# Two matrix transforms as three rounded products each, with mixing outputs and evictions regrouped

## Chip, cores and metric

The kernel runs on one core of a Trainium2 chip, in one launch. The metric is the device time of that launch in microseconds (us). TensorE, VectorE, ScalarE and GpSimd compute; all DMAs are issued from SP's queue.

## What is computed

For each of 16 images of 96 channels of 128x128 pixels, the input is normalised over groups of channels and then goes through three branches of 32 channels whose outputs are concatenated and convolved again. All is float32. Cut to what matters here:

```python
x_0, x_05, x_1 = (x[:, :C0], x[:, C0:C - C0], x[:, C - C0:])
x_0 = _group_conv(x_0, conv0_w[None] * Y0[..., None, None], conv0_b, 1)          # 3x3, 32 channels
Fre = _frft2d(x_05, _frft_mat(H, alpha), _frft_mat(W, alpha))                    # F x F per channel
Mix = _group_conv(concat([Fre.real, Fre.imag]), conv05_w * Y, conv05_b, 0)       # 1x1 mixing
IFRFT = jnp.abs(_frft2d(Fre_out, inverse, inverse)) / (H * W)
mix = _group_conv(concat([fre.real, fre.imag]), conv1_w * Y1, conv1_b, 0)        # of rfft2(x_1)
x_1 = jnp.fft.irfft2(complex(mix[:, :C0], mix[:, C0:]))
out = conv2(concat([x_0, IFRFT, x_1]))                                           # 3x3, 96 channels
```

The angle alpha and the gates Y, Y0, Y1 come from the channel means of each image. The kernel uses that the transforms and the channel mixing commute: per channel it computes a complex product of the channel's image with one matrix pair G from both sides (the fractional branch) and a Hilbert-type product with a transposed image (the Fourier branch). These planes are stored to DRAM, mixed over channels later, and the magnitude is taken there.

## The kernel before, in words

The work goes in steps t from -36 to 511. Step t handles two things: strip t (4 rows of 128 pixels; 32 strips an image, image n = t // 32) and, 36 channels ahead, the transforms of one channel (f = t + 36, 32 channels an image). Steps below 0 have transforms alone; strips from 476 on have none beside them.

*Transforms of a channel* (lines 705 to 735). SP loads raw channels in pairs into two slots (`load_raw`, issued in step f - 38, after the channel before last has been used). `transforms_in` (L705): `ps_t` gets the raw channel times G, 256 columns (real, imaginary). ScalarE's `keep_t` (L964) copies it to `tsb`. One step later `transforms_out` (L720) multiplies the two halves of `tsb` by G again, two products of 256 columns summed in `ps_y`. `transposes` and `conjugates_out` (L714, L729) do the other branch through `ps_ht` and `ps_h`, with a copy by VectorE (`transposed`, L1354). ScalarE's `planes_out` (L980) evicts `ps_y` and `ps_h`; SP stores the five planes. All PSUM tiles here are single, so each product waits until the one before has been evicted. G itself is made once per image and copied to `gmats` by VectorE (`copy_g`, L1280).

*Strip* (L737, `first_conv_and_mixes`). Six products of 256 columns (three taps by two row parities) give the first convolution on the column tiles 0 and 1 of `ps_c0`. Beside them on column tiles 2 and 3 run the mixes: the frequency branch's real part (512 columns, `ps_mix` tile 2), the Fourier branch (512 columns, `ps_mix` tile 3) and the imaginary part in two halves (`ps_c0` tiles 2 and 3). ScalarE then runs, in this order: `raise_half` for the last convolution, `first_rows` (even rows of the first convolution, L992), `squares` (three instructions, L954), `fft_strip` (L970), `planes_out`, `keep_t`, `magnitudes` (square root, L975), `normalise` for strip t + 2 (L936). GpSimd adds the squares (L1091) between `squares` and `magnitudes`, then does `combine` (L1048) or `finish` (L1057) of an output block in six of eight steps. VectorE runs: `fold_half` (L1298), the odd rows of the first convolution (L1373), a piece of statistics of the image after next (L1122), `transposed`, set-up pieces of the next image, and `windows` (L1326), which waits for all evictions of the strip and writes the six transformed rows for the second convolution.

*Second convolution* (L770, `product`). For every batch of 8 strips TensorE does 18 units of 12 products of 256 columns on four column tiles, two or three units in a step, into two PSUM banks in turn; each bank must have been folded before it is used again.

Each engine runs its list in the order of `step(t)`; semaphores (`done`, `before`) tie them. Before strip t + 1 TensorE waits for the evictions of strip t.

Of the kernel before, what the change touches and what calls it, by code (L numbers as in the profile page):

```python
# [13 lines left out]
C = 96  # L14
# [111 lines left out]
def build(nc, x, out, cs):  # L126
# [15 lines left out]
    with ExitStack() as ctx:  # L142
# [53 lines left out]
        gmats = [sb(f"gmat{i}", [N, 3, N]) for i in range(2)]  # L196
        tsb = sb("tsb", [N, 2, N])
# [35 lines left out]
        sq = carve(2, PX)  # L233
# [9 lines left out]
        for name, width in (("gm", 1), ("chm", 1), ("gmc", 1), ("var", 1), ("cst", 6), ("l1", 1),  # L243
# [39 lines left out]
        t_ps, t_sb = sem("t_ps"), sem("t_sb")  # L283
# [3 lines left out]
        x0_sb, c0_ps, c0_sb = sem("x0_sb"), sem("c0_ps"), sem("c0_sb")  # L287
        mix_ps, sq_sb, sum_sb = sem("mix_ps"), sem("sq_sb"), sem("sum_sb")
# [6 lines left out]
        g_sb = sem("g_sb")  # L295
# [7 lines left out]
        credits = [(s, 1) for s in (t_ps, t_sb, ht_ps, ht_sb, y_ps, y_sb,  # L303
                                    h_ps, h_sb, x0_sb, c0_ps, c0_sb, mix_ps, sq_sb, sum_sb, abs_sb,
                                    fft_sb, c0a_sb, dif_sb, low_sb, c2_ps, e_sb, last_sb,
                                    tab_sb, el_sb, g_ps, g_sb, row_ps, row_sb,
# [349 lines left out]
        def _(pe):  # L656
# [80 lines left out]
            def first_conv_and_mixes(n, s, g, k):  # L737
# [7 lines left out]
                for evicted in (c0_sb, c0a_sb, sq_sb, fft_sb):  # L745
                    pe.wait_ge(evicted, before(b))

                def conv_tap(dw):
# [4 lines left out]

                conv_tap(0)
                mm(ps_mix[2 * G:3 * G, :], cur_freq[n % 2][0:C + NP, 0:G], mixin[slot][0:C + NP, 0, px],  # L755
                   start=True, stop=True)
                mm(ps_mix[3 * G:4 * G, :], cur_fft[n % 2][:, :], mixin[slot][:, 1, px],  # L757
                   start=True, stop=(s > 0))
                conv_tap(1)
                conv_tap(2).then_inc(c0_ps, 1)  # L760
                for half in range(2):
                    part = slice(px.start + half * 2 * N, px.start + (half + 1) * 2 * N)
# [748 lines left out]
```

## Time and profile before

| | |
|---|---|
| time before, median of 3 runs (lowest to highest) | 3599.26 us (3596.09 to 3599.58) |
| the profiled execution: time, span | 3600.22 us, 3598.2 us |
| TensorE busy, share of the span | 3474.1 us, 97% |
| VectorE, ScalarE, GpSimd busy | 2979.8 (83%), 2689.6 (75%), 1388.9 us (39%) |
| mean granted TensorE clock | 0.992 |
| DMA | 857.58 MB, mean 238 GB/s |

The span goes from the first to the last instruction of the profiled execution. A float32 matmul shows as two records of PE, each with a weight load (PEld) of its own; records are pipelined, so the distance between starts tells more than a record's length. L711 means line 711 of the kernel before. In the names, `arena` holds most working tiles.

### The profile page before, as it was taken

The numbers are of one execution on the slowest core, as the hardware profiler recorded it, in microseconds if no ns is written. First come the engines' busy times: TensorE is split into PE (matmuls) and PEld (weight loads), VectorE is DVE, ScalarE is ACT, GpSimd is POOL, SyncE is SP. The second block draws the span as 40 slices with busy tenths as digits, with TensorE's granted clock in tenths as the row PEclk, the third lists the DMA queues.
The fourth block names the chain that finished last, engine by engine and source line by source line (L and its number), as shares of the span: only waits on it lengthen the run. The fifth ranks groups of instructions, "written<-read, shape, count | busy, mean of one in ns | idle before, by whom it ended". The sixth has DMA issues, their size and how long they took to land. (4 is left out here: it accounts for less than half of the span.)

```text
span 3598.2 us, 121464 instructions
## 1 busy us (share of the span) xinstructions
PE 3474.1 (97%) x44972; PEld 2226.2 (62%) x44972; DVE 2979.8 (83%) x8746; ACT 2689.6 (75%) x5850; POOL 1388.9 (39%) x904
## 2 busy tenths in 40 slices
PE   5899999999999999999999999999999999999877
PEld 3666666666666666666666666666666666666444
DVE  5588888898888989888898888888888898877776
ACT  2688777787877778787787878778787787877664
POOL 1033434334333444334344343434344343344444
PEclk9999999999999999999999999999999999999989
DMA  7899999999898999999999898999989999889654
GB/s 222 238 262 239 254 239 256 241 260 251 231 269 230 252 262 241 253 242 257 234 264 253 234 268 225 258 248 249 260 233 257 236 255 259 212 216 234 168 156 115
DMA packets 797754, 857.58 MB, mean 238 GB/s; under 512 B 63590, under 2 KB 661300, under 8 KB 797172
## 3 DMA queue, kind: packets, MB, share of 16 engines
q1 hardware_dynamic: 797172, 849.82, 89.0%
q8 instruction: 366, 6.00, 0.7%
q14 instruction: 216, 1.77, 0.2%
HBM read 576.81 MB, written 272.76 MB: 236 GB/s over the span
## 5 line engine op out<-in xcount | busy, mean ns | idle before, releaser
L780 PE MATMUL bank<-tb,u 96*32 96x256 f32 x27648 | 1611.2, 382 | 37.3 <-DVE arena L1316 37.0
L1091 POOL TENSOR_TENSOR arena<-arena 32x512 f32<-32x512 f32 x512 | 672.4, 1313 | 2138.3 <-ACT arena L960 2129.2
L780 PEld LDWEIGHTS bank<-tb,u 96*32 96x32 f32 x27648 | 854.6, 110 | 640.1 <-issue 91.2
L750 PE MATMUL bank<-arena,cur_w 128*32 128x256 f32 x6144 | 761.1, 382 | 31.5 <-ACT arena L950 14.1
L995 ACT ACTIVATE dr<-bank,b0c 32x256 f32<-32x256 f32 x512 | 237.0, 463 | 643.6 <-PE bank L750 638.9
L1334 DVE SCALAR_TENSOR_TENSOR arena<-dr 96x256 f32<-96x256 f32 x513 | 442.1, 862 | 285.4 <-ACT dr L977 280.5
L750 PEld LDWEIGHTS bank<-arena,cur_w 128*32 128x32 f32 x6144 | 361.4, 110 | 321.6 <-issue 37.1
L725 PE MATMUL bank<-gmat,tsb 128*128 128x256 f32 x2048 | 528.4, 381 | 4.8 <-ACT arena L986 4.3
L757 PE MATMUL bank<-arena,cur_fft 128*32 128x512 f32 x1024 | 532.2, 601 | 0.0
L755 PE MATMUL bank<-arena,cur_freq 101*32 101x512 f32 x1024 | 532.1, 601 | 0.0
L1063 POOL TENSOR_TENSOR arena<-arena 128x1024 f32<-128x1024 f32 (+1 forms) x193 | 457.9, 2373 | 15.1
L725 PEld LDWEIGHTS bank<-gmat,tsb 128*128 128x128 f32 x2048 | 387.0, 190 | 61.5 <-ACT tsb L968 10.0
L960 ACT ACTIVATE arena<-bank 32x256 f32<-32x256 f32 x1024 | 378.3, 369 | 5.9
L711 PE MATMUL bank<-gmat,arena 128*128 128x256 f32 x1024 | 355.7, 429 | 4.0 <-DMA arena<-in_x 2.8
L972 ACT ACTIVATE dr<-bank,cur_bf 32x512 f32<-32x512 f32 x512 | 348.1, 680 | 12.9
L977 ACT ACTIVATE dr<-arena 32x512 f32<-32x512 f32 x512 | 323.1, 631 | 42.3 <-POOL arena L1091 30.9
L1358 DVE COPY arena<-bank 128x128 f32<-128x128 f32 x512 | 149.4, 292 | 217.1 <-PE bank L735 205.6
L1344 DVE TENSOR_TENSOR arena<-dr 96x384 f32<-96x384 f32 (+1 forms) x513 | 313.6, 611 | 0.0
L763 PE MATMUL bank<-arena,cur_freq 101*32 101x256 f32 x2048 | 311.3, 382 | 0.0
L958 ACT ACTIVATE arena<-bank 32x512 f32<-32x512 f32 x512 | 301.7, 589 | 12.6
L950 ACT ACTIVATE arena<-arena,cur_rb 128x256 f32<-128x256 f32 x480 | 289.1, 602 | 12.5
L711 PEld LDWEIGHTS bank<-gmat,arena 128*128 128x128 f32 x1024 | 155.5, 188 | 200.1 <-issue 192.5
(153 smaller groups left out, 5506.3 us busy)
## 6 DMA issues: line engine op xcount, KB each, us to landing
planes<-arena SPq DMA_DIRECT2D x512, 320.0 KB, 4.3
arena<-planes SPq DMA_DIRECT2D x256, 384.0 KB
stat_raw<-in_x SPq DMA_DIRECT2D x182, 512.0 KB, 5.6
arena<-in_x SPq DMA_DIRECT2D x704, 128.0 KB, 4.6
arena<-in_x SPq DMA_DIRECT2D x176, 384.0 KB, 4.9
out<-arena SPq DMA_DIRECT2D x176, 384.0 KB, 4.2
arena<-in_x SPq DMA_DIRECT2D x256, 256.0 KB, 4.9
arena<-planes SPq DMA_DIRECT2D x256, 256.0 KB
```

The costliest lines, as they stand in the source:

```text
L711: mm(ps_t[:, 0:2 * N], raw[pair_slot(c)][:, 0, c % 2, :], gmats[m % 2][:, 1:3, :], start=True, stop=True).then_inc(t_ps, 1)
L725: last = mm(ps_y[:, 0:2 * N], tsb[:, part, :], gmats[m % 2][:, 1 - part:3 - part, :], start=(part == 0), stop=(part == 1))
L750: last = mm(ps_c0[odd * G:(odd + 1) * G, 0:2 * N], cur_w0[n % 2][:, dw, odd, :], here[:, :, dw:dw + N], start=(dw == 0), stop=(dw == 2))
L755: mm(ps_mix[2 * G:3 * G, :], cur_freq[n % 2][0:C + NP, 0:G], mixin[slot][0:C + NP, 0, px], start=True, stop=True)
L757: mm(ps_mix[3 * G:4 * G, :], cur_fft[n % 2][:, :], mixin[slot][:, 1, px], start=True, stop=(s > 0))
L780: last = mm(bank[j * G:(j + 1) * G, w * 2 * N:(w + 1) * 2 * N], u2[:, m, dw, third * G:(third + 1) * G], tb[:, g % 2, m, 2 * quarter:2 * q ...
L960: op = act.activation(sq[G:2 * G, 1, half * 2 * N:(half + 1) * 2 * N], ps_c0[(2 + half) * G:(3 + half) * G, 0:2 * N], ACT.Square)
L972: act.activation(dr[2 * G:3 * G, k * ROWS:(k + 1) * ROWS, :], strip(ps_mix[3 * G:4 * G, :]), ACT.Identity, bias=cur_bf[n % 2][2 * G:3 * G, ...
L977: act.activation(dr[G:2 * G, k * ROWS:(k + 1) * ROWS, :], strip(sq[G:2 * G, 0, :]), ACT.Sqrt).then_inc(abs_sb, 1)
L1063: pool.tensor_tensor(ost[slot].rearrange("p a b c -> p b a c")[cut], out4[slot][cut], xres[slot].rearrange("p a b c -> p b a c")[cut], ALU ...
L1091: pool.tensor_tensor(sq[G:2 * G, 0, :], sq[G:2 * G, 0, :], sq[G:2 * G, 1, :], ALU.add).then_inc(sum_sb, 1)
L1334: stt(low[0:C], span(was, 2), -4.0, span(was + 2, 2), ALU.mult, ALU.add).then_inc(low_sb, 1)
```

## The change

The two products with G are done in the type float32r. Each operand is split in a high part, rounded to that type, and a low part, what the rounding left; of the four partial products three are computed (high x high, high x low, low x high), as separate matmuls summed in PSUM. G is split by VectorE in `copy_g`, once per image. The raw channel is split by GpSimd (`split`, a copy and a subtraction), one step ahead. The intermediate is split by ScalarE (`keep_t` writes the high part) and VectorE (`low_t` subtracts it from `ps_t`), and the signal `tl_sb` of `low_t` takes the place of `t_sb`.

The mixing outputs are regrouped: the frequency branch's real and imaginary parts, each as two halves on column tiles 2 and 3, lie side by side in `ps_mix` and have a signal of their own (`freq_ps`); the Fourier branch goes to `ps_c0` in two halves. ScalarE squares both parts in one instruction, before the first convolution's evictions, of which it now does both (VectorE's L1373 goes); `fft_strip` and `magnitudes` become two halves each. GpSimd's sum is 64x256 where it was 32x512, followed by `split`, then `combine` or `finish`. Semaphores are renamed to fit, and `gmats` and `tsb` become `ghi`, `glo`, `thi`, `tlo`, `xhi`, `xlo`. Cut to its core:

```diff
             def transforms_in(m, c):
-                pe.wait_ge(raw_in[pair_slot(c)], pair_use(m, c) * 32)
-                pe.wait_ge(t_sb, before(f))
-                mm(ps_t[:, 0:2 * N], raw[pair_slot(c)][:, 0, c % 2, :], gmats[m % 2][:, 1:3, :],
-                   start=True, stop=True).then_inc(t_ps, 1)
+                pe.wait_ge(xs_sb, done(f))
+                pe.wait_ge(tl_sb, before(f))
+                mm(ps_t[:, 0:2 * N], xhi[:, :], ghi[m % 2][:, 1:3, :], start=True, stop=False)
+                mm(ps_t[:, 0:2 * N], xhi[:, :], glo[m % 2][:, 1:3, :], start=False, stop=False)
+                mm(ps_t[:, 0:2 * N], xlo[:, :], ghi[m % 2][:, 1:3, :], start=False, stop=True)\
+                    .then_inc(t_ps, 1)
...
             def transforms_out(m, c):
-                pe.wait_ge(t_sb, done(f))
+                pe.wait_ge(tl_sb, done(f))
...
                 for part in range(2):
-                    last = mm(ps_y[:, 0:2 * N], tsb[:, part, :], gmats[m % 2][:, 1 - part:3 - part, :],
-                              start=(part == 0), stop=(part == 1))
+                    high, low_part = (g[m % 2][:, 1 - part:3 - part, :] for g in (ghi, glo))
+                    mm(ps_y[:, 0:2 * N], thi[:, part, :], high, start=(part == 0), stop=False)
+                    mm(ps_y[:, 0:2 * N], thi[:, part, :], low_part, start=False, stop=False)
+                    last = mm(ps_y[:, 0:2 * N], tlo[:, part, :], high, start=False, stop=(part == 1))
...
+                def freq(part):
+                    for half in range(2):
+                        last = mm(ps_mix[(2 + half) * G:(3 + half) * G, part * 2 * N:(part + 1) * 2 * N],
+                                  cur_freq[n % 2][0:C + NP, part * G:(part + 1) * G],
+                                  mixin[slot][0:C + NP, 0, mixed(half)], start=True, stop=True)
+                    return last
+
                 conv_tap(0)
-                mm(ps_mix[2 * G:3 * G, :], cur_freq[n % 2][0:C + NP, 0:G], mixin[slot][0:C + NP, 0, px],
-                   start=True, stop=True)
-                mm(ps_mix[3 * G:4 * G, :], cur_fft[n % 2][:, :], mixin[slot][:, 1, px],
-                   start=True, stop=(s > 0))
+                freq(0)
                 conv_tap(1)
+                freq(1).then_inc(freq_ps, 1)
                 conv_tap(2).then_inc(c0_ps, 1)
                 for half in range(2):
-                    last = mm(ps_c0[(2 + half) * G:(3 + half) * G, 0:2 * N], cur_freq[n % 2][0:C + NP, G:2 * G],
-                              mixin[slot][0:C + NP, 0, part], start=True, stop=True)
+                    last = mm(ps_c0[(2 + half) * G:(3 + half) * G, 0:2 * N], cur_fft[n % 2][:, :],
+                              mixin[slot][:, 1, mixed(half)], start=True, stop=(s > 0 or half == 1))
...
             def squares(b):
-                act.wait_ge(mix_ps, done(b))
+                act.wait_ge(freq_ps, done(b))
...
-                act.activation(sq[G:2 * G, 0, :], ps_mix[2 * G:3 * G, :], ACT.Square)
-                for half in range(2):
-                    op = act.activation(sq[G:2 * G, 1, half * 2 * N:(half + 1) * 2 * N],
-                                        ps_c0[(2 + half) * G:(3 + half) * G, 0:2 * N], ACT.Square)
+                act.activation(sq[2 * G:4 * G, :, :], ps_mix[2 * G:4 * G, :].rearrange("p (a b) -> p a b", a=2),
+                               ACT.Square).then_inc(sq_sb, 1)
...
+                    squares(t)
                     first_rows(t, k)
-                    squares(t)
                     fft_strip(n, t, k)
...
+            def split(m, c):
+                f, image = m * S + c, raw[pair_slot(c)][:, 0, c % 2, :]
+                pool.wait_ge(raw_in[pair_slot(c)], pair_use(m, c) * 32)
+                pool.wait_ge(t_ps, before(f))
+                pool.wait_ge(xs_sb, before(f))
+                pool.tensor_copy(xhi[:, :], image).then_inc(xh_sb, 1)
+                pool.wait_ge(xh_sb, done(f))
+                pool.tensor_tensor(xlo[:, :], image, xhi[:, :].bitcast(F32),
+                                   ALU.subtract).then_inc(xs_sb, 1)
...
+            def low_t(m, c):
+                f = m * S + c
+                dve.wait_ge(th_sb, done(f))
+                tt(tlo[:, :, :], ps_t[:, 0:2 * N].rearrange("p (a b) -> p a b", a=2),
+                   thi[:, :, :].bitcast(F32), ALU.subtract).then_inc(tl_sb, 1)
...
-                    ts(dr[0:G, k * ROWS + 1:(k + 1) * ROWS:2, :], strip(ps_c0[G:2 * G, 0:2 * N]),
-                       b0c[G:2 * G, 0:1], None, ALU.add).then_inc(c0_sb, 1)
...
+                if tin is not None and t < 0:
+                    low_t(*tin)
                 if tin is not None:
                     transposed(*tin)
+                if tin is not None and t >= 0:
+                    low_t(*tin)
```

## Rows read from the trace of the kernel before

**Rows 1.** The page: busy time, share of the span and instructions of each engine.
```profile
PE 3474.1 (97%) x44972; PEld 2226.2 (62%) x44972; DVE 2979.8 (83%) x8746; ACT 2689.6 (75%) x5850; POOL 1388.9 (39%) x904
```

**Rows 2.** One image by windows: length, PE, PEld, DVE, ACT, POOL; then line 995 alone.
```profile
1214.85:1429.70 214.85, 214.81 (x2812) 137.58 (x2804) 185.34 (x546) 167.76 (x367) 86.05 (x57) 1.00 0.94 249
...
1214.85:1429.70 214.85, 14.83 (x32) 1.00 0.94 249
```

**Rows 3.** Timeline of one step, TensorE: start us, us, engine, line.
```profile
1803.42 0.70 PE L711 MATMUL bank<-gmat,arena 128*128 128x256 f32 x2
...
1803.96 1.03 PE L725 MATMUL bank<-gmat,tsb 128*128 128x256 f32 x4
...
1804.83 0.27 PE L718 MATMUL bank<-mats,arena 128*128 128x128 f32 x1
...
1804.93 0.39 PE L733 MATMUL bank<-mats,arena 128*128 128x128 f32 x2
...
1805.16 0.39 PE L734 MATMUL bank<-mats,arena 128*128 128x128 f32 x2
...
1809.61 0.70 PE L711 MATMUL bank<-gmat,arena 128*128 128x256 f32 x2
```

**Rows 4.** Groups by line and form: busy us, mean ns, then idle before.
```profile
L958 ACT ACTIVATE arena<-bank 32x512 f32<-32x512 f32 x512 | 301.7, 589 | 12.6
...
L960 ACT ACTIVATE arena<-bank 32x256 f32<-32x256 f32 x1024 | 378.3, 369 | 5.9
...
L972 ACT ACTIVATE dr<-bank,cur_bf 32x512 f32<-32x512 f32 x512 | 348.1, 680 | 12.9
...
L977 ACT ACTIVATE dr<-arena 32x512 f32<-32x512 f32 x512 | 323.1, 631 | 42.3 <-POOL arena L1091 30.9
...
L1373 DVE TENSOR_SCALAR dr<-bank,b0c 32x256 f32<-32x256 f32 x512 | 243.2, 475 | 38.6 <-PE bank L750 22.8
...
L1315 DVE TENSOR_TENSOR arena<-bank,arena 128x256 f32<-128x256 f32 x384 | 158.0, 411 | 14.6 <-ACT arena L918 7.0 <-ACT arena L921 6.3
...
L1091 POOL TENSOR_TENSOR arena<-arena 32x512 f32<-32x512 f32 x512 | 672.4, 1313 | 2138.3 <-ACT arena L960 2129.2 <-DVE arena L1320 9.1
...
L1063 POOL TENSOR_TENSOR arena<-arena 128x1024 f32<-128x1024 f32 x192 | 456.6, 2378 | 15.1
```

**Rows 5.** Timeline around `keep_t` and the next `transforms_in`, two steps.
```profile
1806.65 0.39 ACT L968 ACTIVATE tsb<-bank 128x256 f32<-128x256 f32 x1
...
1841.19 0.28 DVE L1360 COPY arena<-bank 128x127 f32<-128x127 f32 x1
...
1842.86 0.70 PE L711 MATMUL bank<-gmat,arena 128*128 128x256 f32 x2
```

**Rows 6.** Start: timeline of the raw channels, and their DMA issues on the page.
```profile
97.48 0.59 PE L711 MATMUL bank<-gmat,arena 128*128 128x256 f32 x2
...
99.79 1.16 SPq L483 DMA_DIRECT2D arena<-in_x  x2
...
104.60 0.59 PE L711 MATMUL bank<-gmat,arena 128*128 128x256 f32 x2
...
arena<-in_x SPq DMA_DIRECT2D x256, 256.0 KB, 4.9
```

**Rows 7.** End: window of 8 strips, a wait, and the timeline of one loop.
```profile
3448.16:3499.45 51.29, 39.46 (x596) 22.72 (x592) 39.46 (x89) 31.91 (x66) 21.66 (x14) 0.90 0.59 156
...
PE bank L780 <- DVE arena L1316: 8.1, 3, 4.2
...
3483.83 0.40 PE L750 MATMUL bank<-arena,cur_w 128*32 128x256 f32 x2
...
3488.51 0.63 ACT L977 ACTIVATE dr<-arena 32x512 f32<-32x512 f32 x1 [0.73 <-POOL arena L1091]
...
3488.56 2.37 POOL L1063 TENSOR_TENSOR arena<-arena 128x1024 f32<-128x1024 f32 x1
...
3489.18 2.03 DVE L1334 SCALAR_TENSOR_TENSOR arena<-dr 96x256 f32<-96x256 f32 x1 [2.48 <-ACT dr L977]
```

More of the change, by code:

```diff
@@ L195, in build @@
         el = sb("el", [N, 2, N])
-        gmats = [sb(f"gmat{i}", [N, 3, N]) for i in range(2)]
-        tsb = sb("tsb", [N, 2, N])
+        ghi = [sb(f"ghi{i}", [N, 3, N], F32R) for i in range(2)]
+        glo = [sb(f"glo{i}", [N, 3, N], F32R) for i in range(2)]
+        xhi, xlo = sb("xhi", [N, N], F32R), sb("xlo", [N, N], F32R)
+        thi, tlo = sb("thi", [N, 2, N], F32R), sb("tlo", [N, 2, N], F32R)
         prow = sb("prow", [2, 2, 3, N])
@@ L967, in keep_t @@
                 act.wait_ge(y_ps, before(f))
-                act.activation(tsb[:, :, :], ps_t[:, 0:2 * N], ACT.Copy).then_inc(t_sb, 1)
+                act.activation(thi[:, :, :], ps_t[:, 0:2 * N], ACT.Copy).then_inc(th_sb, 1)
             def fft_strip(n, b, k):
                 act.wait_ge(win_sb, window_free(b))
-                act.activation(dr[2 * G:3 * G, k * ROWS:(k + 1) * ROWS, :], strip(ps_mix[3 * G:4 * G, :]),
-                               ACT.Identity, bias=cur_bf[n % 2][2 * G:3 * G, 0:1]).then_inc(fft_sb, 1)
+                act.wait_ge(mix_ps, done(b))
+                for half in range(2):
+                    row = k * ROWS + 2 * half
+                    op = act.activation(dr[2 * G:3 * G, row:row + 2, :],
+                                        strip(ps_c0[(2 + half) * G:(3 + half) * G, 0:2 * N]),
+                                        ACT.Identity, bias=cur_bf[n % 2][2 * G:3 * G, 0:1])
+                op.then_inc(fft_sb, 1)
             def magnitudes(b, k):
                 act.wait_ge(sum_sb, done(b))
-                act.activation(dr[G:2 * G, k * ROWS:(k + 1) * ROWS, :], strip(sq[G:2 * G, 0, :]),
-                               ACT.Sqrt).then_inc(abs_sb, 1)
+                for half in range(2):
+                    row = k * ROWS + 2 * half
+                    op = act.activation(dr[G:2 * G, row:row + 2, :], strip(sq[(2 + half) * G:(3 + half) * G, 0, :]),
+                                        ACT.Sqrt)
+                op.then_inc(abs_sb, 1)
             def planes_out(m, c):
@@ L994, in first_rows @@
                 act.wait_ge(win_sb, window_free(b))
-                act.activation(dr[0:G, k * ROWS:(k + 1) * ROWS:2, :], strip(ps_c0[0:G, 0:2 * N]), ACT.Identity,
-                               bias=b0c[0:G, 0:1]).then_inc(c0a_sb, 1)
+                for odd in range(2):
+                    op = act.activation(dr[0:G, k * ROWS + odd:(k + 1) * ROWS:2, :],
+                                        strip(ps_c0[odd * G:(odd + 1) * G, 0:2 * N]), ACT.Identity,
+                                        bias=b0c[0:G, 0:1])
+                op.then_inc(c0a_sb, 1)
             def step(t):
@@ L1083, in after_output @@
                     pool.wait_ge(px_sb, summed(what[1]) if what[0] is combine else stored(what[1]))
+            def split(m, c):
[7 more added lines that the diff above has]
+                                   ALU.subtract).then_inc(xs_sb, 1)
             def step(t):
+                ahead = channel_in(t + 1)
+                if t < 0:
+                    split(*ahead)
+                    return
                 after_output(t)
+                if channel_in(t) is not None:
+                    pool.wait_ge(xs_sb, done(t - FIRST))
                 pool.wait_ge(sq_sb, done(t))
@@ L1090, in step @@
                     pool.wait_ge(sum_sb, before(t))
-                pool.tensor_tensor(sq[G:2 * G, 0, :], sq[G:2 * G, 0, :], sq[G:2 * G, 1, :],
+                pool.tensor_tensor(sq[2 * G:4 * G, 0, :], sq[2 * G:4 * G, 0, :], sq[2 * G:4 * G, 1, :],
                                    ALU.add).then_inc(sum_sb, 1)
+                pool.wait_ge(sum_sb, done(t))
+                if ahead is not None:
+                    split(*ahead)
                 what = output_step(t)
                 if what is not None:
-                    pool.wait_ge(sum_sb, done(t))
+                    if ahead is not None:
+                        pool.wait_ge(xs_sb, done(t + 1 - FIRST))
                     what[0](*what[2])
-            steps(0, step)
+            split(0, 0)
+            steps(FIRST, step)
             for job in range(job_of(NS - 1, BATCHES - 2, 2), job_of(NS, 0, 0)):
```

37 lines of the change are left out of this document (20 added, 17 removed).

## The prediction

> **What bounds the kernel now.** I read the page's busy shares first, then one image of the steady stretch cut out by windows, then the order of work inside one step, and last the two ends of the run. The page puts TensorE at 97% of the span and VectorE at 83% [rows 1]. Busy shares of TensorE can mislead, so the window of one image is the better witness: in 214.85 us, which hold the 32 strips of an image (32 evictions of line 995), TensorE is busy for 214.81 us at granted clock 1.00, VectorE for 185.34, ScalarE for 167.76, GpSimd for 86.05 [rows 2]. So in the steady stretch TensorE never waits, and time taken from its instruction stream is time saved until another engine becomes late. 476 of the 548 steps carry both a transform and a strip; 36 steps at the start carry transforms alone and the last 36 strips carry none (the schedule runs 36 channels ahead). The three stretches have different limits and are costed apart.
>
> **The transforms on TensorE, the term that decides.** Each float32 product shows as two records. In one step the four records of line 725 start at 1803.96 and line 718 follows at 1804.83: 0.217 us for a record of 256 columns [rows 3]. A step has 6 such records (2 of line 711, 4 of line 725), 1.30 us. The change makes it 3 products into `ps_t` and 6 into `ps_y`, 9 in all, each of 256 columns and with its own load of 128 weight columns. No row shows a rounded product. Bounds from the nearest rows: below, one column a cycle: 0.217 us at the granted full clock of 2.4 GHz are 2.03 cycles a column, so half a record, 0.108 us; above, a whole record, 0.217 us. Lines 718, 733 and 734 load 128 weight columns for each record of 128 columns, and three records take 1804.83 to 1805.16, 0.11 us each [rows 3], so a weight load of that width can be kept up every 0.11 us. I take 0.11 us, the row with the same weight load: 9 x 0.11 = 0.99 us, a gain of 0.31 us in a step, 476 x 0.31 = 148 us. With 0.108 it is 156 us, with 0.115 it is 126 us; the products stop paying at 1.30 / 9 = 0.145 us.
>
> The rows of lines 733 and 734 show a load and a pass sharing their 0.11 us. The Trainium skill speaks against it: its page "TensorE: Matmul & The Clock Gate", Part 3 on packing small matmuls, says that a weight load overlaps a running matmul only when it goes to another row group, and these products fill all row groups. By that rule each product would cost load plus pass, and the change would lose; that case is the second rival.
>
> **The mixing products.** Three float32 outputs move between column tiles: before, 2 products of 512 columns and 2 of 256; after, 6 of 256. On either column tile the columns are the same, 768 in two records each, and they run beside the six taps of line 750. Nothing on TensorE; at worst the two more weight-load pairs of 32 columns, which the other tiles hide. What moves is the signals: the frequency pair is now complete after the second of three groups, one group (0.43 us, two records of 0.217) sooner, and the squares go ahead of `first_rows`.
>
> **ScalarE.** `first_rows` gains a second 0.463 (14.83 / 32 [rows 2]); `squares` becomes one instruction like line 958 (0.589) where there were 0.589 + 2 x 0.369; `fft_strip` becomes 2 x 0.463 for 0.680; `magnitudes` two halves of line 977 (0.631 for 512 columns; about 0.42 each) [rows 4]. Sum: +0.46 - 0.74 + 0.25 + 0.21 = +0.18 us a step, 5.8 us an image, to 173.6 us of some 205. Nothing, hidden under TensorE. But `planes_out` and `keep_t` stand behind these, so `keep_t` comes no earlier.
>
> **VectorE.** Line 1373 goes (0.475), `low_t` comes: a read of PSUM and SBUF over 128x256 like line 1315, 0.411 [rows 4]. Two more instructions an image in `copy_g`, about 0.8 us. The sum is -0.07 us a step: 184 us of 205, or 90% where it was 86%. The new wait is what matters. `low_t` needs `keep_t` of the same step, and the next `transforms_in` needs `low_t`. In the example step `keep_t` runs at 1806.65 for 0.39 and the next line 711 starts at 1809.61 [rows 3, 5]: 2.57 us, from which `low_t` with two signals takes 0.5 and the shorter step 0.31. Behind `low_t` on VectorE stand the set-up pieces of the next image and `windows`. Where VectorE is late this room shrinks: in one such step line 1360 ends at 1841.47 and line 711 follows at 1842.86 [rows 5], 1.39 us. A few steps in the second half of each image are like this, so I charge 1.5 us an image, 15 images, +22 us; the lower end is 0, the upper end is the first rival.
>
> **GpSimd.** Its sum falls from 32x512 to 64x256. From 1313 ns for 512 elements and 2378 for 1024 [rows 4], an element costs 2.1 ns, so the sum takes 0.78, and the copy and the subtraction over 128 columns at most 0.52 each. Net at most +0.51 us a step on an engine 40% busy. `split` runs a step before `transforms_in` needs it; if a raw channel is late, `combine`/`finish` and the next sum stand behind it in GpSimd's queue, and ScalarE's root behind the sum, with most of a step to spare. The two engines get in each other's way: line 1063 holds GpSimd from 3488.56 for 2.37 us, and line 1334 of VectorE, started at 3489.18, lasts 2.03 us, to the end of it, where such a width takes 0.41 [rows 4, 7]. `finish` comes up to 0.5 us later or, with the earlier squares, earlier: between -0.5 and +0.5 us for VectorE in some steps, inside its room; I take 0. SP issues the same transfers in the same order on the same signals; only their use is a step sooner, which the steady stretch can bear.
>
> **Start.** Here raw channels arrive just in time: line 711 of one channel at 97.48, the load of the pair three channels on at 99.79, its landing 4.9 us later, its use at 104.60 [rows 6]. From one to the other are three steps, 7.12 us; the second channel of the pair follows a step later without a wait. `split` now stands between landing and use, about 1.1 us with its signals, so four steps take 1.1 us more, 0.28 each, over about 30 steps: +8 us (0 to +20).
>
> **End.** The last strips have no transforms and yet take 51.29 us for 8 strips, with TensorE busy for 39.46 [rows 7]; TensorE waits for the fold of line 1316 there. The loop is convolution, squares, sum, root, windows, fold. From line 750 at 3483.83 to the end of line 977 at 3488.51 + 0.63 it is 5.31 us [rows 7]. After the change: two groups of 0.43 and the 0.18 by which a record outlasts its spacing, squares 0.59, four evictions of 0.46, two roots of 0.42: 4.33, or 0.98 less. That counts where the loop ends last, which I put at five steps of eight (there the second half of a step's products needs the bank that is folded in the same step): 36 x 5/8 x 0.98 = -22 us (0 to -53, TensorE's whole idle time).
>
> **Sum.** -148 + 22 + 8 - 22 = -140 us against the profiled execution's 3600.22, which is 1 us above the median of the runs: 3460 us.
>
> **Rivals.**
> 1. *The loop of the end becomes the floor.* VectorE at 90% has little to give, and without transforms the strips take 51.29 / 8 = 6.41 us today, hardly less than with them. If that holds in the middle, an image takes 205.2 plus what the set-up pieces add today (214.85 less 24 steps of 6.19 [rows 3] and 8 that are six records of 0.217 longer, 208.5: 6.4): 211.6, a gain of 3.3 us in each of 15 images: 3600 - 49 + 8 - 22 = 3537 us. For it: TensorE waits there for VectorE. Against: the same change shortens that loop. Chance 0.15.
> 2. *A rounded product holds TensorE as long as a float32 record*, because its weight load is not hidden or its pass is no shorter: 0.217 x 9 = 1.95 us against 1.30, +0.65 a step, +309 us, and 3600 + 309 + 8 - 22 = 3895 us. It decides from 0.145 us a product. For it: the weight load is as long as the pass, so nothing is spare. Against: the spacing of lines 733 and 734. Chance 0.11.
> 3. *The rounded type is not one pass but is run like float32*, two records each: 18 x 0.217 = 3.9 us, +2.6 a step, about 4830 us. Nothing in the trace speaks for it. Chance 0.02.
>
> **How the numbers follow.** My forecast has the remaining 0.72. Its own spread: 0.108 us a product, no stalls and a quick end give about 3415; 0.115 us with 40 us of stalls gives about 3500. The range reaches on to the first rival, 3415 to 3550, and leaves out rivals 2 and 3 and a few tails, under 0.2. Differences under 0.2% (7 us) can't be told from none. Faster: forecast and rival 1, less 0.02 for stalls that take everything, 0.85; same 0.02; slower 0.13 from rivals 2 and 3.
>
> **What would show it.** In the profile after: 9 records where there were 6, spaced 0.11 us (0.22 would be rival 2, twice the number of records rival 3); an image of 205 to 207 us with TensorE still busy for all but 2 us of it; a small wait of the transforms for `low_t` in the set-up steps only; line 1373 gone and the sum near 0.78 us; the start some 8 us longer; 8 strips of the end in 46 to 48 us. TensorE waiting for VectorE in ordinary steps, with an image of 210 us or more, would be rival 1. Wrong altogether: product spacing over 0.145 us.

## The result and the profile after

The changed kernel takes 3573.45 us, median of 5 runs (3567.8 to 3583.25), against 3599.26 (3596.09 to 3603.16) beside it: ratio 0.9933, 95% interval 0.9922 to 0.9943. It is faster by 0.7%, clear of the spread between runs, but by 26 us where 140 were forecast, and outside the range. The profiled execution took 3583.25 us, span 3581.5, mean granted clock 0.984 (before 0.992).

The page's busy shares, then four stretches by windows (columns as in [rows 2]): image 5 from its first strip to that of image 6, an ordinary step of it (step 13), its step 28, and 8 strips of the end. The last fence has steps 13 and 28 of image 5 in the kernel before.

```profile
PE 3396.7 (95%) x48556; PEld 2261.6 (63%) x48556; DVE 2843.6 (79%) x8778; ACT 2836.7 (79%) x6362; POOL 1591.3 (44%) x1928
```

```profile
1229.78:1446.53 216.75, 211.58 (x3036) 139.51 (x3031) 178.15 (x550) 176.72 (x397) 99.75 (x120) 0.98 0.94 249
1314.76:1320.73 5.97, 5.97 (x95) 4.00 (x91) 4.76 (x17) 5.48 (x14) 1.59 (x4) 1.00 0.47 156
1414.09:1424.57 10.48, 7.41 (x95) 4.27 (x91) 10.33 (x32) 5.71 (x14) 5.09 (x5) 0.81 0.94 238
3483.17:3522.41 39.24, 35.10 (x632) 21.26 (x628) 31.16 (x82) 34.50 (x74) 18.02 (x15) 1.00 0.84 205
```

```profile
1296.99:1303.17 6.18, 6.18 (x88) 3.99 (x84) 5.89 (x17) 5.20 (x13) 2.17 (x2) 1.00 0.51 163
1398.65:1404.83 6.18, 6.18 (x88) 3.98 (x84) 6.03 (x21) 4.58 (x11) 2.77 (x2) 1.00 1.11 238
```

An image of before was full of TensorE work [rows 2]; now TensorE stands still for 5.17 us of one, and the image is 2 us longer than before instead of 7 shorter. The ordinary step does what was meant: 5.97 us with TensorE never idle, where the same step of before lasted 6.18. Step 28 lasts 10.48 us with 3.07 idle and VectorE busy almost throughout. The 8 strips of the end fell from 51.29 [rows 7] to 39.24 us, far more than forecast.

The groups that answer to [rows 4], from the page, and what TensorE's second convolution (line 793) waited for:

```profile
L793 PE MATMUL bank<-tb,u 96*32 96x256 f32 x27648 | 1622.5, 383 | 85.2 <-DVE arena L1365 82.0
L1129 POOL TENSOR_TENSOR arena<-arena 64x256 f32<-64x256 f32 x512 | 418.7, 818 | 1481.6 <-ACT arena L971 1396.2
L971 ACT ACTIVATE arena<-bank 64x512 f32<-64x512 f32 x512 | 303.4, 593 | 471.5 <-PE bank L765 469.7
L985 ACT ACTIVATE dr<-bank,cur_bf 32x256 f32<-32x256 f32 x1024 | 477.8, 467 | 19.3
L1084 POOL TENSOR_TENSOR arena<-arena 128x1024 f32<-128x1024 f32 (+1 forms) x193 | 462.6, 2397 | 15.1
L994 ACT ACTIVATE dr<-arena 32x256 f32<-32x256 f32 x1024 | 423.9, 414 | 19.1 <-POOL arena L1129 0.8
L1406 DVE TENSOR_TENSOR tlo<-bank,thi 128x256 fp32r<-128x256 f32 x512 | 216.1, 422 | 231.9 <-ACT thi L978 231.1
L1112 POOL CAST xhi<-arena 128x128 fp32r<-128x128 f32 x512 | 198.6, 388 | 323.7 <-DMA arena<-in_x 221.6
```

Each new instruction costs about what was put down for it: sum 0.82 us (forecast 0.78), `low_t` 0.42 (0.41), split copy 0.39 (at most 0.52), evictions 0.467 and 0.414. What has grown is in the first line: TensorE waits 82 us for VectorE's fold (line 1365), where it waited 37 for the fold before (line 1316). Within strips 0 to 476 alone (window 161 to 3357 us) it is 63 us, while the products that have to wait for `low_t` (lines 713 and 730) have 1.3 us of idle time before them in all, most of that from the split:

```profile
L793 PE MATMUL bank<-tb,u 96*32 96x256 f32 x25268 | 1477.6, 382 | 63.9 <-DVE arena L1365 63.1 <-DVE tb L1401 0.8
...
L730 PE MATMUL bank<-ghi,thi 128*128 128x256 f32 x952 | 269.5, 283 | 0.0
...
L713 PE MATMUL bank<-ghi,xhi 128*128 128x256 f32 x476 | 184.8, 388 | 1.3 <-POOL xlo L1114 0.8
```

**Where in the run.** The first record of line 756 (750 before) marks a strip's start. By these starts the run falls into four stretches: first strip at 161.2 us (before 150.2); strips 0 to 476 take 3196.3 us (3180.3); the last 35 strip distances 178.9 (222.8); the rest 45 in both. With 0.22 us less in 476 steps the body should be 3180.3 - 104.7 = 3075.6; it is 121 us above that (0.01 us in the step would move this by 5). Summed over the first 14 images, ordinary steps lose their 0.22 each time, while step 28 of an image is longer by 55 us in all, step 29 by 16, step 8 by 9, steps 24 and 31 by some 4 each. `finish` of GpSimd stands in steps 1, 4 and 7 of every 8; all these steps hold one or follow one.

**Step 28 from inside**, timeline of image 6 by engine: start us, us, then engine, line and operation.

```profile
1632.49 0.59 ACT L971 ACTIVATE arena<-bank 64x512 f32<-64x512 f32 x1 [0.93 <-PE bank L765]
```

```profile
1633.30 0.99 POOL L1129 TENSOR_TENSOR arena<-arena 64x256 f32<-64x256 f32 x1 [1.25 <-issue]
1634.36 0.63 POOL L1112 CAST xhi<-arena 128x128 fp32r<-128x128 f32 x1
1635.07 0.59 POOL L1114 TENSOR_TENSOR xlo<-arena,xhi 128x128 fp32r<-128x128 f32 x1
1635.73 2.40 POOL L1084 TENSOR_TENSOR arena<-arena 128x1024 f32<-128x1024 f32 x1
```

```profile
1633.28 0.42 DVE L1383 SCALAR_TENSOR_TENSOR arena<-dr 96x256 f32<-96x256 f32 x1
1633.62 1.22 DVE L1393 TENSOR_TENSOR arena<-dr 96x512 f32<-96x512 f32 x1
...
1635.26 0.68 DVE L1399 SCALAR_TENSOR_TENSOR tb<-arena 96x256 f32<-96x256 f32 x1
1635.86 2.43 DVE L1400 SCALAR_TENSOR_TENSOR tb<-arena 96x128 f32<-96x128 f32 x1
...
1638.75 0.41 DVE L1365 SCALAR_TENSOR_TENSOR arena<-bank,arena 128x256 f32<-128x256 f32 x1
```

```profile
1639.21 2.79 PE L793 MATMUL bank<-tb,u 96*32 96x256 f32 x24 [2.98 <-DVE arena L1365]
1641.77 0.64 PE L756 MATMUL bank<-arena,cur_w 128*32 128x256 f32 x2
```

VectorE reaches the windows of strip 27 late, behind set-up pieces of the next image, at 1633.28. By then the squares of strip 28 have ended, and GpSimd starts sum, split and `finish` at 1633.30, right into the windows. Line 1400, 0.28 us on a free machine, lasts 2.43, to the end of `finish`. The windows take 5.2 us; the fold behind them ends at 1639.16; TensorE has stood still for 2.98 us. It then runs at granted clock 0.50, the lower of its two levels (1.2 GHz), to about 1645.8: the pair of taps at 1641.77 takes 0.64 us. By windows:

```profile
1639.00:1645.80 6.80, 6.59 (x54) 3.49 (x55) 5.94 (x23) 1.76 (x4) 0.81 (x2) 0.50 0.21 68
```

The step is 10.4 us long (strip starts at 1631.38 and 1641.77), 4.4 over the ordinary one: 2.98 of standing still, and half of the 2.8 us at the lower clock. The next step begins with the other 4.0 us at that clock and is 1.9 us over its length, so this stall costs twice its own length. Over strips 0 to 476 TensorE is idle for 75 us more than before (83.8 against 8.8), and the trace's clock records have it at 0.50 for 85 us (before 3). Counting half of that time as lost, an estimate, gives 41 us more, and the two together 116 of the 121.

The same pattern was there before [rows 7], line 1334 with `finish`, and I had put its change at zero. The Trainium skill states the mechanism: "SBUF — State Buffer", section "SBUF: two separate sides", says that VectorE and GpSimd share a port pair, that whichever instruction starts first holds it to its end, and that a VectorE instruction with two SBUF inputs needs it when the one of GpSimd reads SBUF. The rows agree: line 1400, started 0.13 us after `finish`, lasts 2.43 us beside its 2.40.

### The profile page after: what moved, and what is told of

Same layout as the page of the kernel before. It is cut to its first block, busy times and chain, and to the rows that moved or that the text cites. A ratio compares the mean times of both kernels' runs of the same rounds, so it can differ in the third digit from the quotient of the medians.

```text
span 3581.5 us, 131126 instructions
## 1 busy us (share of the span) xinstructions
PE 3396.7 (95%) x48556; PEld 2261.6 (63%) x48556; DVE 2843.6 (79%) x8778; ACT 2836.7 (79%) x6362; POOL 1591.3 (44%) x1928
## 4 chain that ended last, share of the span: by engine, by line
PE 72%; DVE 10%; ACT 9%; issue 5%; SPq 1%; DMA 1%; POOL 0%; ACTq 0%; DVEq 0%; POOLq 0%
PE bank L793 34%; PE bank L756 14%; PE bank L713 3%; PE bank L730 3%; PE bank L731 2%; PE bank L732 2%; PE bank L739 2%; PE bank L740 2%; ACT dr L1014 2%; ACT dr L994 2%; ACT dr L985 2%; DVE tb L1399 2%; PE bank L722 2%; DVE arena L1393 1%; DVE tb L1400 1%
## 5 line engine op out<-in xcount | busy, mean ns | idle before, releaser
L1129 POOL TENSOR_TENSOR arena<-arena 64x256 f32<-64x256 f32 x512 | 418.7, 818 | 1481.6 <-ACT arena L971 1396.2
L971 ACT ACTIVATE arena<-bank 64x512 f32<-64x512 f32 x512 | 303.4, 593 | 471.5 <-PE bank L765 469.7
L1014 ACT ACTIVATE dr<-bank,b0c 32x256 f32<-32x256 f32 x1024 | 477.9, 467 | 22.2 <-PE bank L756 3.2
L985 ACT ACTIVATE dr<-bank,cur_bf 32x256 f32<-32x256 f32 x1024 | 477.8, 467 | 19.3
L994 ACT ACTIVATE dr<-arena 32x256 f32<-32x256 f32 x1024 | 423.9, 414 | 19.1 <-POOL arena L1129 0.8
L776 PE MATMUL bank<-arena,cur_fft 128*32 128x256 f32 x2048 | 316.0, 386 | 0.0
L1074 POOL TENSOR_TENSOR arena<-arena 128x512 f32<-128x512 f32 (+1 forms) x193 | 248.1, 1285 | 125.6 <-DVE arena L1369 116.2
L730 PE MATMUL bank<-ghi,thi 128*128 128x256 f32 x1024 | 294.9, 288 | 7.3 <-DVE tlo L1406 7.3
L731 PE MATMUL bank<-glo,thi 128*128 128x256 f32 x1024 | 290.6, 284 | 0.0
L732 PE MATMUL bank<-ghi,tlo 128*128 128x256 f32 x1024 | 290.3, 284 | 0.0
```

The costliest lines, as they stand in the source:

```text
L730: mm(ps_y[:, 0:2 * N], thi[:, part, :], high, start=(part == 0), stop=False)
L731: mm(ps_y[:, 0:2 * N], thi[:, part, :], low_part, start=False, stop=False)
L732: last = mm(ps_y[:, 0:2 * N], tlo[:, part, :], high, start=False, stop=(part == 1))
L985: op = act.activation(dr[2 * G:3 * G, row:row + 2, :], strip(ps_c0[(2 + half) * G:(3 + half) * G, 0:2 * N]), ACT.Identity, bias=cur_bf[n % ...
L994: op = act.activation(dr[G:2 * G, row:row + 2, :], strip(sq[(2 + half) * G:(3 + half) * G, 0, :]), ACT.Sqrt)
L1014: op = act.activation(dr[0:G, k * ROWS + odd:(k + 1) * ROWS:2, :], strip(ps_c0[odd * G:(odd + 1) * G, 0:2 * N]), ACT.Identity, bias=b0c[0: ...
```

## Experiments

Theory **handover**: GpSimd's work, started earlier (sum) and pushed back (`finish`, behind the split), meets VectorE's late windows, so the fold is late. Rival **own work**: VectorE is late by what it was given itself, `low_t` and `copy_g`. Rival **price**: the rounded products. All results in one table; the stretches are those named above, from the profiled executions (that of the changed kernel is 10 us above its median), and each ratio is to runs of the kernel before taken beside it; "stalls" is strips 0 to 476 above 3075.6 us, or above 3180.3 with float32 transforms.

| kernel | median us | ratio to before, 95% | first strip | strips 0 to 476 | stalls | last strips |
|---|---|---|---|---|---|---|
| before | 3599.26 | | 150.2 | 3180.3 | 0 | 222.8 |
| changed | 3573.45 | 0.9922 to 0.9943 | 161.2 | 3196.3 | 121 | 178.9 |
| fp32_transforms | 3611.36 | 1.0022 to 1.0046 | 151.2 | 3228.1 | 48 | 188.0 |
| rounded_old_mixing | 3673.47 | 1.0190 to 1.0226 | 160.5 | 3253.6 | 178 | 221.9 |
| order_old | 3516.14 | 0.9747 to 0.9780 | 158.6 | 3130.8 | 55 | 183.6 |
| pool_after_windows | 3496.34 | 0.9699 to 0.9728 | 158.8 | 3118.9 | 43 | 172.9 |
| finish_small | 3492.80 | 0.9682 to 0.9711 | 155.5 | 3122.4 | 47 | 172.0 |
| g_low_once | 3552.94 | 0.9844 to 0.9873 | 159.9 | 3176.3 | 101 | 171.4 |
| old_output_first | 3672.45 | 1.0176 to 1.0211 | 159.5 | 3243.5 | 168 | 223.6 |
| pw_halves | 3502.65 | 0.9705 to 0.9734 | 158.5 | 3117.3 | 42 | 173.6 |
| split_after_windows | 3507.45 | 0.9724 to 0.9756 | 158.9 | 3124.7 | 49 | 172.4 |
| narrow_low | 3487.1 (one run) | | 159.4 | 3108.1 | | 174.6 |
| pw_order_old | 3522.53 | 0.9765 to 0.9799 | 158.1 | 3136.4 | 61 | 183.2 |
| fp32_pw | 3548.76 | 0.9844 to 0.9885 | 148.0 | 3181.6 | 1 | 172.9 |

### One half of the change alone

fp32_transforms: the changed kernel with the products, `keep_t`, `copy_g` and waits of before, without split and `low_t`.

```diff
-mm(ps_t[:, 0:2 * N], xhi[:, :], ghi[m % 2][:, 1:3, :], start=True, stop=False)
...
+mm(ps_t[:, 0:2 * N], raw[pair_slot(c)][:, 0, c % 2, :], gmats[m % 2][:, 1:3, :], start=True, stop=True)
```

> New mixing products, squares and evictions, but the float32 transforms of the kernel before: no split, no low_t, two instructions in copy_g. Theory (handover): the lost time of the changed kernel comes from the earlier sum, and the GpSimd work behind it, running into VectorE's late chain of windows in steps 27 to 29 of an image. That is kept here without the split: the last 36 strips stay near 179 us (44 below before), the first strip is back near 150 us, the steps after set-up still lose some, 30 us or so over the images, so about 3585 us, between 3570 and 3590. Rival (own work): VectorE is late because low_t and the two more instructions of copy_g were given to it; then nothing is lost in the body and the time is 3599 - 44 = 3555 us. Rival 2 (transform price): the rounded products themselves idle TensorE; then also 3555 us here.

Measured 3611 us: slower than before. The end gains 35 us, the body loses 48 (step 28 of 14 images: 32), with less work on VectorE than either kernel. Own work and price fall as the sole cause; handover had the sign right and the size too small. Its last strips run the code of the changed kernel and yet took 188.0 us at granted clock 0.95, where the changed kernel took 178.9 at 0.98 and g_low_once below 171.4 at 1.00: differences of this size at the end go with the clock.

rounded_old_mixing: the kernel before with the rounded transforms.

```diff
-act.activation(tsb[:, :, :], ps_t[:, 0:2 * N], ACT.Copy).then_inc(t_sb, 1)
+act.activation(thi[:, :, :], ps_t[:, 0:2 * N], ACT.Copy).then_inc(th_sb, 1)
...
+split(*ahead)
```

> The rounded transforms with the split, low_t and the four instructions of copy_g, but mixing, squares and evictions as before, first_rows ahead of squares. Theory (handover): the sum comes after the windows again, so most of the 118 us of stalls goes: 3599 - 105 for the transforms (0.22 us in 476 steps) + 11 for the start + some 20 us of stalls, about 3525 us, the last 36 strips near 223 us as before. Rival (own work): the stalls stay whole, 3599 - 105 + 11 + 118 = 3623 us.

Measured 3673 us, worse than every account. The transforms alone make the kernel slower, with stalls now in ordinary steps too. Timeline of its step 13 of image 7, by engine:

```profile
1773.40 2.67 POOL L1069 TENSOR_TENSOR arena<-arena 128x1024 f32<-128x1024 f32 x1
1777.10 1.47 POOL L1114 TENSOR_TENSOR arena<-arena 32x512 f32<-32x512 f32 x1 [1.03 <-issue]
...
1773.40 0.42 DVE L1368 SCALAR_TENSOR_TENSOR arena<-dr 96x256 f32<-96x256 f32 x1 [0.23 <-ACT dr L983]
1773.74 2.48 DVE L1376 TENSOR_TENSOR arena<-dr 96x128 f32<-96x128 f32 x1
...
1779.64 1.50 PE L786 MATMUL bank<-tb,u 96*32 96x256 f32 x24 [1.17 <-DVE arena L1350]
```

With the long sum of before (1.3 us) and the split ahead of it, `finish` starts at 1773.40, the instant at which the windows start. My "the sum comes after the windows again" forgot the `finish` behind it. So each half alone is slower than before, and the two together are faster. That it is the short, early sum that makes room for the split is read from this timeline; a version with this mixing and the wait that comes next was not run.

### Moving GpSimd's work against the windows

order_old puts `first_rows` ahead of `squares` again; pool_after_windows adds one wait.

```diff
+first_rows(t, k)
 squares(t)
-first_rows(t, k)
```

> The changed kernel with first_rows again ahead of squares in ScalarE's queue, so that squares end and the sum starts some 0.93 us later in each step (two first_rows of 0.467). Theory (handover): part of the sums moves behind the windows, the stalls in steps 28, 29 and 8 shrink by a third to a half, the end loses part of its 44 us (36 strips x up to 0.5 us): 3530 to 3565 us. Rival (own work): the stalls stay and the end gives back, 3575 to 3595 us.

```diff
+pool.wait_ge(win_sb, window_done(t - 1))
 pool.wait_ge(sq_sb, done(t))
```

> The changed kernel with one more wait on GpSimd: it starts the sum of a strip only when VectorE has ended the windows of the strip before. Theory (handover): no sum, split or finish can start inside a late chain of windows, the chain of steps 27 to 29 takes near 2.4 us instead of 5.2, and most of the 118 us goes: 3480 to 3530 us, if the later sum does not make the next windows late in turn. Rival (own work): VectorE's chain is late by its own instructions, the stalls stay, 3570 us or more, since the sums, and with them the roots, come later in just these steps.

Measured 3516 and 3496 us. Neither takes any work from an engine; one changes the order of ScalarE's evictions, the other only makes GpSimd wait, and 57 and 77 us go (order_old more than its range allowed). That decides between the theories. Image 5 and its step 28 in pool_after_windows by windows, then the windows chain of the step shown above (image 6) by timeline:

```profile
1200.80:1411.76 210.96, 209.00 (x3036) 138.78 (x3032) 176.94 (x549) 176.60 (x397) 97.82 (x120) 1.00 0.97 254
...
1384.52:1390.70 6.18, 6.16 (x95) 3.89 (x91) 6.09 (x23) 4.98 (x13) 2.35 (x5) 1.00 1.06 251
```

```profile
1597.53 0.42 DVE L1384 SCALAR_TENSOR_TENSOR arena<-dr 96x256 f32<-96x256 f32 x1
1597.88 0.68 DVE L1394 TENSOR_TENSOR arena<-dr 96x512 f32<-96x512 f32 x1
...
1599.22 0.28 DVE L1401 SCALAR_TENSOR_TENSOR tb<-arena 96x128 f32<-96x128 f32 x1
1599.42 0.28 DVE L1402 SCALAR_TENSOR_TENSOR tb<-arena 96x128 f32<-96x128 f32 x1
...
1599.95 0.41 DVE L1366 SCALAR_TENSOR_TENSOR arena<-bank,arena 128x256 f32<-128x256 f32 x1
```

The chain takes 2.2 us where it took 5.2, step 28 6.18 us where it took 10.48, at granted clock 1.00.

split_after_windows has the wait behind the sum instead:

```diff
 pool.wait_ge(sum_sb, done(t))
+pool.wait_ge(win_sb, window_done(t - 1))
 if ahead is not None:
```

> The changed kernel with GpSimd waiting for the windows of the strip before only after the sum, ahead of split, combine and finish, so that the sum still starts as early as in the changed kernel. Theory (GpSimd's long instructions hold the windows): finish and split leave the windows, the sum stays in them; the stalls fall by more than with finish cut alone (3493 us) less what the waiting costs: 3480 to 3510 us. If the early sum does much of the harm, a clear difference to the version whose sum waits too (3496 us): 3515 to 3545 us.

Measured 3507 us: with only split, `combine` and `finish` held back, 66 of the 77 us go. The early sum itself costs 11 us at most.

pw_order_old is pool_after_windows with the order of order_old:

```diff
+first_rows(t, k)
 squares(t)
-first_rows(t, k)
```

> The version whose sum waits for the windows (3496 us) with first_rows ahead of squares again. Theory (the place of GpSimd's work against the windows is what counts, and the order of ScalarE's evictions only set that place): with the wait the order is worth nothing in the body; the end gives back up to 0.3 us in each of 36 strips: 3494 to 3507 us. Rival (the order of ScalarE's evictions helps by itself, by an earlier first_rows for the windows): 3475 to 3488 us.

Measured 3522.5 us, above both accounts: the wait and the old order do not add, and together they are worse than the wait alone by 26 us, 17 in the body and 10 at the end. Timeline of the end of step 25 and of step 26 there (image 7); step 26 has 14 of the 17 us:

```profile
1797.11 0.72 POOL L1130 TENSOR_TENSOR arena<-arena 64x256 f32<-64x256 f32 x1 [5.17 <-ACT arena L971]
...
1798.80 2.38 POOL L1084 TENSOR_TENSOR arena<-arena 128x1024 f32<-128x1024 f32 x1
...
1799.20 2.00 DVE L1311 TENSOR_TENSOR cur_tab<-cols,trig 128x8 f32<-128x8 f32 x1
...
1801.94 0.67 PE L816 MATMUL bank<-el,mats 128*128 128x256 f32 x2 [1.22 <-DVE el L1321]
```

Here the sum waits for the later squares, `finish` comes later, and it meets a set-up instruction of 8 elements a row (2.00 us), for whose successor TensorE waits. In pool_after_windows the same instruction takes 1.03 and TensorE waits 0.23. By these rows the slot that matters is the one between one strip's windows and the next strip's set-up pieces and windows: GpSimd too late costs as well, though less (26 us) than too early (77).

### Whose share is it

finish_small: `finish` adds one row of 128 columns of its 1024 from the third image on.

```diff
+if job >= 2 * JOBS and not edge:
+    cut = slice(0, N), slice(0, 1), slice(0, 1)
 pool.tensor_tensor(ost[slot].rearrange("p a b c -> p b a c")[cut], out4[slot][cut],
```

> The changed kernel, but GpSimd's finish (2.4 us, three in eight steps) adds only one row of 128 columns of its 1024 from the third image on, so the residual is missing from most of the output. Every stall was found in a step after a finish. Theory (finish holds the windows): 95 to 110 of the 118 us of stalls go, 3465 to 3480 us, and steps 28, 29 and 8 fall to their length without a stall. Rival (own work: VectorE is late by low_t and copy_g, and the sum or the split does as much harm): the stalls shrink by no more than a third, 3535 us or more.

Measured 3493 us, between the two accounts: 81 us go, of which 74 in strips 0 to 476. `finish` is the larger part but not all; 16 us more than before stay in step 28, where sum and split still stand in the late windows.

g_low_once: `copy_g` makes the low parts only for `m < 2`.

```diff
+if m < 2:
     tt(low_part[:, 1:3, :], both, high[:, 1:3, :].bitcast(F32), ALU.subtract)
...
+else:
+    dve.sem_inc(g_sb, 1)
```

> The changed kernel, but copy_g makes the low parts of the transform matrices for the first two images only (the later images use those, which leaves two of its four instructions, some 0.8 us of VectorE an image, out). Theory (finish holds the windows): the late chain starts a little earlier and meets the same finish; 0 to 1 us an image, 3560 to 3573 us. Rival (own work): VectorE's lateness falls by what it is given less, at half clock twice that, 2 to 4 us in each of 13 images, 3520 to 3547 us.

Measured 3553 us, between the two: 20 us for 0.8 us of VectorE's work in each of 14 images. The stalls fall by 20 too, but from a profiled execution 10 us above its median, so 10 to 20 is what these runs can tell. So own work has a share, as what makes VectorE late enough to be met.

old_output_first: rounded_old_mixing with `combine` and `finish` ahead of the split.

```diff
+what[0](*what[2])
 if ahead is not None:
     split(*ahead)
-what[0](*what[2])
```

> The rounded transforms on the old mixing and evictions (3673 us), with GpSimd's combine and finish ahead of the split again, straight behind the sum as in the kernel before. Theory (finish holds the windows, because the split pushed it some 1.1 us back to where the windows of the next step start): the stalls of steps 2, 10, 13, 16, 18, 26 and 28 shrink; 3673 - 60 to 3673 - 140, 3535 to 3610 us. Rival (the split itself, or low_t and copy_g, make VectorE late): the split now stands in the windows in its place, 3650 us or more.

Measured 3672 us: a miss of handover as put down, no gain at all. The stalls moved: behind `finish` the split is too late, and TensorE waits for it directly in step 2 of an image.

```profile
1695.09 2.38 POOL L1069 TENSOR_TENSOR arena<-arena 128x1024 f32<-128x1024 f32 x1
...
1697.98 0.78 POOL L1099 TENSOR_TENSOR xlo<-arena,xhi 128x128 fp32r<-128x128 f32 x1
...
1698.81 0.39 PE L713 MATMUL bank<-ghi,xhi 128*128 128x256 f32 x1 [1.11 <-POOL xlo L1099]
```

In either of the two orders tried on the old mixing, one of `finish` and split is late.

pw_halves: pool_after_windows with `finish` as two instructions of 512 columns.

```diff
+for half in range(2):
+    cut = whole, slice(half * ROWS // 2, (half + 1) * ROWS // 2), parts
```

> The version whose sum waits for the windows of the strip before (3496 us), with finish as two instructions of 512 columns (1.3 us each by the row of combine) in place of one of 1024 (2.4 us). What is left of the stalls is a set-up instruction of VectorE, 2.28 us beside a finish in step 28, where it takes 0.18 alone. Theory (finish holds VectorE for the whole instruction): VectorE gets in between the halves, up to 1 us an image, 3480 to 3493 us. Rival (it is the amount of GpSimd's work that counts, not the length of one instruction): 3494 to 3500 us.

Measured 3502.65 us, ratio 0.9705 to 0.9734 beside 0.9699 to 0.9728: no gain, so halving `finish` does not help this version, and what the remaining 43 us are stays partly open. Step 29 holds 14 of them (set-up pieces beside `finish`); the rest is spread over steps 8 and 24 to 31.

fp32_pw: fp32_transforms with the wait of pool_after_windows.

```diff
+pool.wait_ge(win_sb, window_done(t - 1))
 pool.wait_ge(sq_sb, done(t))
```

> The new mixing and evictions with the float32 transforms (3611 us, 48 us lost in the body, 35 us gained at the end), and GpSimd's sum waiting for the windows of the strip before. Theory (the mixing part loses in the body by the earlier sum alone, which pulls the sum and the finish behind it into the late windows): the 48 us go, the end keeps or betters its gain: 3550 to 3570 us. Rival (ScalarE's added evictions cost the body its 48 us): 3600 to 3615 us.

Measured 3549 us, 63 us less than without the wait. The body is at 3181.6, that of before: all 48 us that the mixing half lost there go with GpSimd's earlier start, and none are left for ScalarE's added evictions. The end takes 172.9. Set beside pool_after_windows (3496 us), the transforms are worth 52 us with the wait in both: the 105 of the products, less 11 at the start and less the 42 us of stalls that are left with them and not without.

### The price of a product

narrow_low: pool_after_windows with the three products of the matrices' low part on 128 of 256 columns.

```diff
-mm(ps_t[:, 0:2 * N], xhi[:, :], glo[m % 2][:, 1:3, :], start=False, stop=False)
+mm(ps_t[:, 0:N], xhi[:, :], glo[m % 2][:, 1, :], start=False, stop=False)
```

> The version whose sum waits for the windows (3496 us, ordinary step 5.96 us), with the products of the matrices' low part on 128 of the 256 columns: three of the nine products of a step, so the low-part term is missing from half of the columns. If a product's 0.12 us are its pass (a column a cycle at 2.4 GHz is 0.107 us, and 0.013 more), the three take 0.06 to 0.07 us and the ordinary step 5.80 us. If they are the load of 128 weight columns, which stays, the three take 0.11 us or more and the step 5.93 to 5.96 us.

First the products in the changed kernel's timeline, then in narrow_low's:

```profile
1801.76 0.28 PE L730 MATMUL bank<-ghi,thi 128*128 128x256 f32 x1
1801.88 0.28 PE L731 MATMUL bank<-glo,thi 128*128 128x256 f32 x1
1802.00 0.28 PE L732 MATMUL bank<-ghi,tlo 128*128 128x256 f32 x1
1802.12 0.28 PE L730 MATMUL bank<-ghi,thi 128*128 128x256 f32 x1
```

```profile
1802.64 0.28 PE L730 MATMUL bank<-ghi,thi 128*128 128x256 f32 x1
1802.75 0.22 PE L731 MATMUL bank<-glo,thi 128*128 128x128 f32 x1
1802.82 0.34 PE L732 MATMUL bank<-ghi,tlo 128*128 128x256 f32 x1
1802.99 0.28 PE L730 MATMUL bank<-ghi,thi 128*128 128x256 f32 x1
```

Three products take 0.36 us in the one, 0.35 in the other: the narrow one is followed sooner (0.07) and its successor later (0.17). Half the columns give back nearly nothing, the ordinary step is 5.93 us for 5.96. The weight loads of these products (PEld) start every 0.12 us in both kernels, here in narrow_low:

```profile
1802.64 0.19 PEld L731 LDWEIGHTS bank<-glo,thi 128*128 128x128 f32 x1
1802.76 0.19 PEld L732 LDWEIGHTS bank<-ghi,tlo 128*128 128x128 f32 x1
```

So the columns do not set the pace, and a load and a pass one after the other would have got shorter with them. The load of 128 weight columns, 0.12 us a product, is what fits. A fixed cost of issuing each product does not: the products of line 793, with loads of 32 columns on four column tiles side by side, go at 72 records in 4.09 us, 0.06 each.

## Why the prediction was wrong, point by point

- **The step that failed: "A few steps in the second half of each image are like this, so I charge 1.5 us an image, 15 images, +22 us".** The stalls are 121 us, 8 an image. The place was mostly right (step 28 and its neighbours, set-up steps; step 8 was not foreseen), the price was not, because the wait was taken for one of `low_t`. In strips 0 to 476 TensorE waits at most 1.3 us for `low_t`, and 63 us for the fold behind the windows, which GpSimd holds up. The prediction saw that pattern in [rows 7] and put its change "between -0.5 and +0.5 us ... I take 0"; it asked how much later `finish` comes, not on which VectorE instruction it then falls. fp32_pw and pool_after_windows show that this term was the decisive one. It left out, too, that TensorE falls to 1.2 GHz after such a stall, 6.8 us at clock 0.50 in the one shown and some 41 of the 121 us in all.
- **The transforms**: 0.11 us a product from the spacing of lines 718, 733 and 734; measured 0.12, and the step 0.22 shorter instead of 0.31, 105 us instead of 148. The mechanism was right, a rounded product being far cheaper than a float32 record pair; the term was 43 us too large. Rivals 2 and 3 did not occur: there are nine records, and eight of the nine are followed after 0.12 us. Only the first of a step, behind the taps, is followed after 0.22 to 0.23; the first two records of before took 0.54 to line 725 instead of 0.43 in the same place [rows 3].
- **Start**: +8 forecast, +11 measured. Only kernels with the split show it (fp32_transforms +1), and TensorE waits 15.7 us for the split in the run (line 713), 0.8 of it after the first strip. finish_small shows +5, though no `finish` runs before the first strip, so some us of this term are spread.
- **End**: -22 forecast, -44 measured. The 8 strips are 12 us shorter, 1.5 a strip, where the loop was costed at 0.98 shorter in five steps of eight. TensorE now idles 4.1 us instead of 11.8 there, and the granted clock is 1.00 where it was 0.90 [rows 7]; so part of the gain is clock, which the working left out. For the 8 strips the idle time gives 7.7 of the 12 us, and 0.90 of the clock over 51.29 us stands for about 5 (an estimate). How much is line 1373's going was not separated.
- **Sum**: start and end together come out 19 us better than forecast (-33 for -14), the transforms 43 worse, the stalls 99 worse. That is 123 us, the distance from the 3460 of the forecast to the 3583 of the profiled execution.
- **Rival 1** named VectorE as the floor, with 211.6 us an image. By length the images come closer to it than to the forecast, but its reason, VectorE's own load, does not hold: ordinary steps never wait, and pool_after_windows has the same VectorE list at 210.6 (mean of 13 images; changed kernel 216.2). VectorE's busy time misleads here, since it counts the time held up: an image of fp32_pw shows 152 us busy on VectorE where [rows 2] show 185, with only line 1373 gone (15 us).
- The chances (0.85 for faster) had the sign, but all of it was laid on 3550 us or less. The forecast's own spread ended near 3500 because the stalls had an upper end of 40 us, and the range went on to 3550 for the sake of rival 1, which is not what happened.

## What to carry to other kernels

Before moving work on GpSimd, or anything that sets when it starts, lay its instructions beside VectorE's in the timeline of the latest step, not of an ordinary one: an instruction of a few tenths that lasts as long as its neighbour shows the collision, and one wait that keeps the two apart can be worth more than the change itself (77 us here for one line). Busy shares count held-up time as work, so they cannot tell a loaded engine from a blocked one. The version with the rounded transforms, the new mixing and that wait beats both kernels: 3496 us, 0.9714 of before.

## What was not expected of the hardware

A rounded product of 256 columns with its own 128 weight columns comes every 0.12 us, and halving the columns of one in three leaves the three at 0.35 us: the weight loads, which start every 0.12 us in both kernels, go on beside the products. A VectorE instruction on 8 elements a row lasted 2.00 us beside a GpSimd addition. And the stall that follows is paid for again: after 2.98 us of idleness TensorE was granted 0.50 for 6.8 us.
